# Feed-forward weights made tile by tile inside the feed-forwards, their tables inside the first attention

## The chip, the cores and the metric

One core of a Trainium2 chip runs the whole program. The metric is the device time of one execution in microseconds (us).

## The reference

Four sub-layers over 1024 tokens of width 512, each followed by a residual add and a layer norm. The change concerns the two feed-forwards; both are `down(silu(gate) * up)` with 1376 features.

```python
# first feed-forward: 4-bit weights, groups of 128 rows
W[i, j] = scale[g[i], j] * (nibble[i, j] - (zero[g[i], j] + 1))
# second feed-forward: each block of 64 weights rounded to a 16-entry code times the block's largest value
x = layernorm(x + attention0(x)); x = layernorm(x + ffn(x, W_gu, W_d))
x = layernorm(x + attention1(x)); x = layernorm(x + ffn(x, dq1, dq2, dq3))
```

## The kernel before

Products are kept accurate by splitting each operand into a high and a low fp32r part and running three matmuls (`product`). The first attention walks four groups of 16 steps, groups 1 and 2 in a hardware loop. Then `gptq_block` loads the packed weights, builds zero, scale and one-hot tables on VectorE, and makes all gate, up and down weights in 35 pieces: TensorE selects a row's zero and scale with one-hot matmuls, VectorE shifts, subtracts and multiplies. Only then does `ffn_block` run its 22 units (11 feature tiles of 128, for each of two token halves). After the second attention, which has stored its coded weights in DRAM, `nf4_block` loads and transposes them, ScalarE copies them out, and the second `ffn_block` follows. Blocks are separated by barriers, so a weight block must be finished before its feed-forward starts.

Of the kernel before, what the change touches and what calls it, by code (L numbers as in the profile page):

```python
# [7 lines left out]
F32 = mybir.dt.float32  # L8
# [8 lines left out]
P = 128  # L17
# [9 lines left out]
INTER = 1376  # L27
FT = 11
# [179 lines left out]
def l0_attention_block(nc, x, X, XT, CQ, KC, CV, signals, norm, normed, ident, ident_d, banks, w_down, lat_cos_d, lat_sin_d,  # L208
                       w_nr, w_ou, cos_d, sin_d, mask_d):

    NP = 2
    with ExitStack() as ctx:
# [13 lines left out]
        mask = sb("mask", [P, P], F32)  # L226
        mask_r, ident_r = sb("mask_r", [P, P], R32), sb("ident_r", [P, P], R32)
        straight, crossed = sb("straight", [P, 2, HALF], F32), sb("crossed", [P, 2, HALF], F32)
        probs = sb("probs", [P, 2, NP * 3 * P], F32)
        dip, total, share = sb("dip", [P, 2, 4], F32), sb("total", [P, 2, 4], F32), sb("share", [P, 2, 4], F32)  # L230
        LN = QL + LAT + ROPE
        lat_raw, lat_w = sb("lat_raw", [P, KT, LN], F32), pair("lat_w", [P, KT, LN])
        lat_cos, lat_sin = sb("lat_cos", [P, SEQ], F32), sb("lat_sin", [P, SEQ], F32)
        lat_straight, lat_cross = sb("lat_straight", [P, 2, HALF], F32), sb("lat_cross", [P, 2, HALF], F32)
# [8 lines left out]
        lat_landed, lat_w_hi, lat_w_ready = sem("lat_landed"), sem("lat_w_hi"), sem("lat_w_ready")  # L243
        lat_done, lat_hi, lat_crossed, lat_rotated = (sem("lat_done"), sem("lat_hi"), sem("lat_crossed"),
                                                      sem("lat_rotated"))
        lat_low, lat_ready = sem("lat_low"), sem("lat_ready")
        passed = {"pool": sem("passed_pool")}
# [49 lines left out]
        def _(sp):  # L297
            sp.dma_start(ident[:, :], ident_d).then_inc(ident_landed, 16)
            for i in range(TT // 2):
                sp.dma_start(X[:, 2 * i:2 * i + 2, :], x[2 * i * P:2 * (i + 1) * P, :]  # L300
                             .rearrange("(t p) d -> p t d", p=P)).then_inc(x_landed[i], 16)
                if i == 0:
                    sp.dma_start(lat_raw[:, :, :], w_down.rearrange("(k p) m -> p k m", p=P)).then_inc(lat_landed, 16)
            sp.dma_start(lat_cos[:, :], lat_cos_d).then_inc(lat_landed, 16)
            sp.dma_start(lat_sin[:, :], lat_sin_d).then_inc(lat_landed, 16)
            sp.dma_start(cos[:, :], cos_d).then_inc(tables, 16)
            sp.dma_start(sin[:, :], sin_d).then_inc(tables, 16)
            sp.dma_start(mask[:, :], mask_d).then_inc(tables, 16)
# [201 lines left out]
        def _(pe):  # L510
            def latents(units):

                for u in units:
                    at, h, rows = lat_units[u]
                    for k in range(KT):
                        last = product(pe, banks[u][0:rows, :], lat_w[:, k, at:at + rows],
# [170 lines left out]
        def _(dve):  # L687
            dve.memset(WUV.hi[:, :, 1, :].bitcast(F32), 0.0)
            dve.memset(WUV.lo[:, :, 1, :].bitcast(F32), 0.0).then_inc(blank, 1)
            dve.memset(crossed[0:LAT, :, :], 0.0)  # L690
            dve.memset(CQ.lo[QP:P, 1, :].bitcast(F32), 0.0)
# [6 lines left out]
            dve.tensor_copy(lat_w.hi[:, :, :], lat_raw[:, :, :]).then_inc(lat_w_hi, 1)  # L698
            dve.wait_ge(lat_w_hi, 1)
            dve.tensor_tensor(lat_w.lo[:, :, :], lat_raw[:, :, :], lat_w.hi[:, :, :].bitcast(F32), ALU.subtract)\  # L700
# [4 lines left out]
            dve.tensor_copy(mask_r[:, :], mask[:, :]).then_inc(tables_round, 1)  # L705
# [10 lines left out]
            def key_latents_rotated():  # L716
# [3 lines left out]
                for h in range(2):  # L720
                    dve.wait_ge(lat_done, 5 + h)
                    bank, row = banks[4 + h], lat_straight[:, h, :]
                    dve.tensor_tensor(two(row), two(bank[:, :]), wide(lat_cos[:, :]), ALU.mult)
# [8 lines left out]
            def key_value_latents_low():  # L732

                for h in range(2):
# [5 lines left out]
                                  CV.hi[:, :, LAT:2 * LAT].bitcast(F32), ALU.subtract).then_inc(lat_ready, 1)  # L740

            def body(g, first, last):
# [59 lines left out]
                if first:  # L802
# [7 lines left out]
                    key_value_latents_low()  # L810
                    for name in names[4:]:
                        rotate(name)
                for n in range(L0_STEPS):
# [768 lines left out]

def ffn_block(nc, tag, X, XT, ident, banks, WGU, WD, signals, flipped, norm, normed, out, stored):

    with ExitStack() as ctx:
# [9 lines left out]
        h_hi, h_lo, downed, added = sem("h_hi"), sem("h_lo"), sem("downed"), sem("added")  # L1595
        HT = TT // 2
        UNITS = 2 * FT
        late = range(TT - 2, TT)
        block = ctx.enter_context(nc.Block())

        def cells(u, i):

            m, s = u % FT, u % 2
            if i < 2:
                src = WGU[:, :, i * FT * P + m * P:i * FT * P + (m + 1) * P]
# [4 lines left out]

        @block.gpsimd
        def _(pool):
            def split_low(u, i):
                if u >= UNITS:
                    return
                src, hi, lo = cells(u, i)
                pool.wait_ge(part_hi[i], u + 1)
                pool.tensor_tensor(lo, src, hi.bitcast(F32), ALU.subtract).then_inc(part_lo[i], 1)  # L1618

            for u, i in ((0, 0), (0, 1), (1, 0), (1, 1), (0, 2)):  # L1620
                split_low(u, i)
            for u in range(UNITS):
                split_low(u + 2, 0)
                split_low(u + 2, 1)
                split_low(u + 1, 2)

        @block.scalar
        def _(act):
            def split_high(u, i):
# [3 lines left out]
                wait(act, (gated, upped, downed)[i], u - 1)  # L1633
                act.activation(hi, src, ACT.Copy).then_inc(part_hi[i], 1)  # L1634

            split_high(0, 0)
            for t in range(HT):
                high_tile(act, XT, banks[t], signals, flipped, t)
                if t == 1:
                    split_high(0, 1)  # L1640
            deviation(act, norm, normed - 1, 1, late)
            for u, i in ((1, 0), (1, 1), (0, 2)):
                split_high(u, i)
            for t in range(HT, TT):
                high_tile(act, XT, banks[t], signals, flipped, t)
            for u in range(UNITS):
# [417 lines left out]
```

## Time and profile before

| what | value |
| --- | --- |
| time, median of 3 (lowest to highest) | 2500.93 us (2497.93 to 2501.97) |
| profiled execution: its own time / its span | 2504.47 us / 2502.3 us |
| granted TensorE clock, mean of the span | 0.955 |
| busy: TensorE / VectorE / ScalarE / GpSimd | 91% / 71% / 58% / 63% |
| first `f_hidden` to the 22nd of the first feed-forward | 657.3 to 827.2 us, 8.1 us a unit |
| first product of the second feed-forward | 2305.35 us |

```profile
PE   7899999956999789999999999999999999987998
DVE  5677677749522489888888888888888888972132
PEclk8999999975899899999999999999999999998999
```

The three lines give, for 40 equal slices of the span (62.6 us each), the busy share of TensorE and of VectorE in tenths and the granted TensorE clock in tenths of full speed. The first feed-forward's weight stage lies in the slices 8 to 10 (counted from 0), the second's in slice 36.

### The profile page before, as it was taken

Reading aid. Unit: us, or ns where it says so; the run is one execution under the profiler, and the core shown is the slowest. Engines: PE = TensorE matmul, PEld = TensorE weight load, DVE = VectorE, ACT = ScalarE, POOL = GpSimd, SP = SyncE. Lnnn points to the kernel's source line nnn. Section 1 sums busy time; section 2 is a strip of 40 time slices with the busy share of each in tenths; the row PEclk is TensorE's granted clock in tenths of the full one; section 3 lists DMA queues with packets and bytes.
Section 4 is the critical chain, followed back from the end, with each engine's and each line's share of the span. In section 5 each row is a group of like instructions: output and inputs, shape, how many; then the busy total and the mean of one; then the engine's idle time right before and its main releaser. Section 6 shows DMA issues by size and latency. Waiting matters only on the chain. (4 is left out here: it accounts for less than half of the span.)

```text
span 2502.3 us, 44127 instructions
## 1 busy us (share of the span) xinstructions
PE 2282.1 (91%) x14117; PEld 2003.4 (80%) x14117; DVE 1771.3 (71%) x3132; ACT 1452.4 (58%) x3980; POOL 1576.2 (63%) x1336
## 2 busy tenths in 40 slices
PE   7899999956999789999999999999999999987998
PEld 5888888843788688888888888888888888876886
DVE  5677677749522489888888888888888888972132
ACT  2667676630333267676666676676676776664332
POOL 3575757300344487887878878778878788751542
PEclk8999999975899899999999999999999999998999
DMA  3110101010000210111111101101111111003000
GB/s 99 33 42 23 44 22 51 1 43 0 1 1 1 73 50 25 55 38 43 47 39 48 52 19 54 56 25 55 39 38 52 39 45 43 18 5 144 1 17 17
DMA packets 41348, 93.68 MB, mean 37 GB/s; under 512 B 4836, under 2 KB 6760, under 8 KB 39808
## 3 DMA queue, kind: packets, MB, share of 16 engines
q1 hardware_dynamic: 41092, 90.55, 11.0%
q8 instruction: 127, 2.08, 0.3%
q14 instruction: 129, 1.06, 0.1%
HBM read 79.78 MB, written 10.75 MB: 36 GB/s over the span
## 5 line engine op out<-in xcount | busy, mean ns | idle before, releaser
L1138 POOL TENSOR_TENSOR a_nf_acc<-a_nf_acc,a_nf_term 128x512 f32<-128x512 f32 (+1 forms) x416 | 589.4, 1417 | 141.2 <-ACT a_nf_term L1232 74.1
L1618 POOL TENSOR_TENSOR f_w_lo<-WGU,f_w_hi 128x512 fp32r<-128x512 f32 x88 | 115.0, 1308 | 347.5 <-ACT f_w_hi L1634 347.3
L1192 ACT ACTIVATE a_probs<-bank,a_dip 128x128 f32<-128x128 f32 (+1 forms) x512 | 208.7, 420 | 194.3 <-DVE a_dip L1473 194.3
L1201 ACT ACTIVATE a_probs<-a_probs,a_share 128x128 f32<-128x128 f32 (+1 forms) x512 | 192.2, 461 | 68.8 <-DVE a_share L1479 68.8
L1119 POOL TENSOR_TENSOR a_qk_lo<-a_straight,a_qk_hi 128x512 fp32r<-128x512 f32 (+1 forms) x160 | 197.0, 1235 | 36.9 <-ACT a_qk_hi L1178 36.9
L1543 DVE TENSOR_SCALAR a_nf_term<-a_nf_unit 128x512 f32<-128x512 f32 (+1 forms) x288 | 211.8, 780 | 3.4 <-DVE a_nf_unit L1526 0.6
L63 PE MATMUL bank<-a_wo_hi,a_ot_hi 128*128 128x512 f32 x512 | 211.9, 414 | 0.0
L1484 DVE TENSOR_TENSOR a_pt_lo<-bank,a_pt_hi 128x384 fp32r<-128x384 f32 x256 | 140.8, 550 | 90.5 <-ACT a_pt_hi L1209 89.8
L65 PE MATMUL bank<-a_wo_hi,a_ot_lo 128*128 128x512 f32 x512 | 200.9, 392 | 0.0
L64 PE MATMUL bank<-a_wo_lo,a_ot_hi 128*128 128x512 f32 x512 | 200.5, 392 | 0.0
L1178 ACT ACTIVATE a_qk_hi<-a_straight 128x512 fp32r<-128x512 f32 (+1 forms) x160 | 94.3, 589 | 175.0 <-DVE a_straight L1458 175.0
L1684 DVE TENSOR_TENSOR f_hidden<-bank,f_act_gate 128x512 f32<-128x512 f32 x44 | 30.5, 692 | 231.3 <-PE bank L65 213.7
L451 ACT ACTIVATE a_probs<-bank,a_dip 128x128 f32<-128x128 f32 (+1 forms) x256 | 104.3, 420 | 135.3 <-DVE a_dip L775 135.3
L1347 PE MATMUL bank<-ident,a_probs 128*128 128x128 f32 x768 | 134.2, 284 | 52.8 <-DVE a_pt_lo L1484 52.8
L63 PE MATMUL bank<-a_wvk_hi,XT_hi 128*128 128x320 f32 x512 | 171.4, 335 | 5.9 <-DVE a_crossed L1455 5.9
L371 POOL TENSOR_TENSOR a_straight<-a_straight,a_crossed 128x512 f32<-128x512 f32 x64 | 82.1, 1284 | 131.7 <-DVE a_crossed L758 131.7
L64 PE MATMUL bank<-a_wvk_lo,XT_hi 128*128 128x320 f32 x512 | 160.7, 314 | 0.0
L65 PE MATMUL bank<-a_wvk_hi,XT_lo 128*128 128x320 f32 x512 | 160.4, 313 | 0.0
L1347 PEld LDWEIGHTS bank<-ident,a_probs 128*128 128x128 f32 x768 | 86.1, 142 | 85.6 <-DVE a_pt_lo L1484 76.7
L1458 DVE TENSOR_TENSOR a_straight<-a_straight,a_crossed 128x512 f32<-128x512 f32 (+1 forms) x160 | 148.6, 929 | 5.5
L63 PE MATMUL bank<-a_pt_hi,a_vl_hi 128*128 128x256 f32 (+1 forms) x512 | 138.1, 270 | 11.4 <-DVE a_pt_lo L1484 11.3
L63 PE MATMUL bank<-XT_hi,a_wql_hi 128*128 128x256 f32 x512 | 144.0, 281 | 0.0
(251 smaller groups left out, 8470.3 us busy)
## 6 DMA issues: line engine op xcount, KB each, us to landing
a_raw<-in_l_o SPq DMA_DIRECT2D x64, 256.0 KB, 2.6
a_raw<-in_l_vk SPq DMA_DIRECT2D x32, 384.0 KB, 3.1
a_raw<-in_l_ql SPq DMA_DIRECT2D x32, 320.0 KB, 2.9
a_raw<-in_l_ou SPq DMA_DIRECT2D x32, 288.0 KB, 2.8
n_codes<-coded_w SPq DMA_DIRECT2D x8, 1056.0 KB, 12.8
a_raw<-in_l_nr SPq DMA_DIRECT2D x16, 384.0 KB, 3.0
a_nf_raw<-in_w_nf SPq DMA_DIRECT2D x24, 256.0 KB, 2.6
coded_w<-a_nf_acc SPq DMA_DIRECT2D x24, 256.0 KB, 2.0
```

Of the source, the lines that this page charges most:

```text
L63: pe.matmul(out, lh, rh, start=first, stop=False)
L64: pe.matmul(out, lh, rl, start=False, stop=False)
L65: return pe.matmul(out, ll, rh, start=False, stop=last)
L1119: pool.tensor_tensor(rope_cell(name, QK.lo), src, rope_cell(name, QK.hi).bitcast(F32), ALU.subtract)\
L1138: pool.tensor_tensor(acc, left, nf_term[:, i % CODE_RING, 0:w], ALU.add).then_inc(nf_added, 1)
L1192: act.activation(probs[:, n % 2, col:col + keys], bank[:, at:at + keys], ACT.Exp, bias=dip[:, n % 2, i:i + 1], accum_out=total[:, n % 2, i ...
L1201: ins = act.activation(cell, cell, ACT.Copy, scale=share[:, n % 2, i:i + 1])
L1347: last_ = pe.transpose(TURN[:, i * P:(i + 1) * P], probs[:, n % 2, col:col + P], ident[:, :])
L1458: dve.tensor_tensor(row, row, crossed[:, 0:n], ALU.add).then_inc(rope_sum, 1)
L1484: dve.tensor_tensor(PT.lo[:, at], TURN[:, 0:3 * P], PT.hi[:, at].bitcast(F32), ALU.subtract)\
L1543: dve.tensor_scalar(nf_term[:, i % CODE_RING, 0:w], nf_unit[:, 0:w], -BOUNDS[k], JUMPS[k], ALU.is_ge, ALU.mult).then_inc(nf_terms, 1)
L1618: pool.tensor_tensor(lo, src, hi.bitcast(F32), ALU.subtract).then_inc(part_lo[i], 1)
```

## The change

Both weight blocks are gone. The first attention's hardware loop is unrolled, and its VectorE program calls `prepare(n)` in each step: it builds the one-hot matrices and one stacked table (zeros, high and low parts of the scales), so that a selection of zero and of scale is one matmul each. `ffn_block` makes its weights itself, in thirds of a feature tile, two tiles ahead, within the first token half. Gate and up products have one bank each instead of two, and two banks are the ring in which weights are made. ScalarE splits one unit ahead instead of two.

```diff
         def groups(eng, body):
             body(0, True, False)
-            with eng.Fori(1, L0_GROUPS - 1) as g:
+            for g in range(1, L0_GROUPS - 1):
                 body(g, False, False)
             body(L0_GROUPS - 1, False, True)
...
+            sp.dma_start(q_odd[:, :], q["odd_shift"]).then_inc(q_landed, 16)
+            sp.dma_start(q_number[:, :], q["number"]).then_inc(q_landed, 16)
+            def indices():
+                sp.wait_ge(lat_ready, 1)
+                sp.dma_start(q_index[:, 0:KT * P], q["g_gu"].partition_broadcast(P)).then_inc(q_landed, 16)
+                sp.dma_start(q_index[:, KT * P:NG], q["g_d"].partition_broadcast(P)).then_inc(q_landed, 16)
+            def wide_scales():
+                sp.wait_ge(q_ready, 1)
+                sp.dma_start(q_wide[64:P, :], q["scale"][:, 0:2 * C]).then_inc(q_landed, 16)
+                sp.dma_start(packed[32:64, 0:344].rearrange("g (a w) -> g a w", a=2), q["z_gu"]).then_inc(q_landed, 16)
...
+            def words():
+                sp.wait_ge(q_ready, 3)
+                sp.dma_start(packed[:, :], q["q_gu"]).then_inc(q_landed, 16)
             def body(g, first, last):
                 at, place = span("pieces", first, last, g)
                 for _, name in l0_pieces(first, last):
+                    if first and name == ("OU", 3, 0, 0):
+                        indices()
+                    if first and name == ("NR", 2, 0, 1):
+                        wide_scales()
+                    if g == 1 and name == ("NR", 2, 0, 1):
+                        down_scales()
+                        words()
                     kind, i, h, ahead = name
...
+            linked = [0]
+            def link(ins):
+                ins.then_inc(q_chain, 1)
+                linked[0] += 1
+                dve.wait_ge(q_chain, linked[0])
+            def place_wrapped(at, n):
+                link(dve.tensor_scalar(place_of[:, at], q_index[:, at], 0.0, float(n), ALU.is_lt, ALU.mult))
+            def place_added(at):
+                link(dve.tensor_tensor(place_of[:, at], q_index[:, at], place_of[:, at].bitcast(F32), ALU.add))
+            def place_bounded(at, n):
+                link(dve.tensor_scalar(place_of[:, at], place_of[:, at].bitcast(F32), 0.0, float(n - 1), ALU.max, ALU.min))
+            def place_hot(at, i):
+                link(dve.tensor_scalar(hot[:, i, at], place_of[:, at].bitcast(F32), q_number[:, i:i + 1], None, ALU.is_equal))
...
+            def zeros_in_table(src, to):
+                link(dve.tensor_scalar(table[0:32, to], packed[0:32, src], 1.0, None, ALU.add))
+            def high_in_table(src, to):
+                link(dve.tensor_copy(table[64:P, to], q_wide[64:P, src]))
+            def low_in_table(src, to):
+                link(dve.tensor_tensor(table[96:P, to], q_wide[96:P, src], table[96:P, to].bitcast(F32), ALU.subtract))
+            def prepare(n):
+                gate_up, down = slice(0, KT * P), slice(KT * P, NG)
+                third = lambda i: slice(960 * i, min(960 * (i + 1), 2 * C))
+                own, below = slice(0, D), slice(2 * C, NQ)
+                if n == 2:
+                    dve.wait_ge(q_landed, 64)
+                    place_wrapped(gate_up, G1)
+                    place_added(gate_up)
+                elif n == 3:
+                    place_bounded(gate_up, G1)
+                    place_hot(gate_up, 0)
+                    place_hot(gate_up, 1)
+                elif n == 4:
+                    place_wrapped(down, G2)
+                elif n == 5:
+                    place_added(down)
+                    dve.sem_inc(q_ready, 1)
+                elif n == 6:
+                    place_bounded(down, G2)
+                elif n in (7, 8):
+                    place_hot(down, n - 7)
+                elif n == 10:
+                    dve.wait_ge(q_landed, 96)
+                    dve.memset(packed[0:32, :].rearrange("g (a c) -> g a c", a=2)[:, :, INTER:C], 0)
+                    wide_zeros(range(4))
+                elif n == 11:
+                    wide_zeros(range(4, 8))
+                elif n in (12, 13, 14):
+                    zeros_in_table(third(n - 12), third(n - 12))
+                elif n in (15, 16, 17):
+                    high_in_table(third(n - 15), third(n - 15))
+                elif n in (18, 19, 20):
+                    low_in_table(third(n - 18), third(n - 18))
+                    if n == 20:
+                        dve.sem_inc(q_ready, 1)
+                elif n == 22:
+                    dve.wait_ge(q_landed, 128)
+                    for i in range(8):
+                        ins = dve.tensor_scalar(packed[0:32, i:D:8], packed[32:64, 0:D // 8], 4 * i, 15,
+                                                ALU.logical_shift_right, ALU.bitwise_and)
+                    link(ins)
+                elif n == 23:
+                    zeros_in_table(own, below)
+                    high_in_table(own, below)
+                elif n == 24:
+                    low_in_table(own, below)
+                    dve.sem_inc(q_ready, 1)
+                elif n in (28, 29):
+                    dve.wait_ge(q_landed, 144)
+                    at = slice((n - 28) * C, (n - 27) * C)
+                    link(dve.tensor_scalar(packed[:, at], packed[:, at], q_odd[:, 0:1], None, ALU.logical_shift_right))
...
                     if not (first and n < 2):
                         out_low(n - 2)
+                    prepare(L0_STEPS * g + n)
                     if not (first and n < 1):
                         probs_low(n - 1, 1)
...
         gated, upped, silued, product_done = sem("gated"), sem("upped"), sem("silued"), sem("product_done")
         h_hi, h_lo, downed, added = sem("h_hi"), sem("h_lo"), sem("downed"), sem("added")
+        spread, made, loaded = sem("spread"), sem("made"), [sem(f"loaded{m}") for m in range(FT)]
         HT = TT // 2
         UNITS = 2 * FT
         late = range(TT - 2, TT)
+        GATE, UP, ring, OUT = banks[0], banks[1], banks[2:4], banks[4:8]
+        C = FT * P
+        THIRDS = 3
+        EACH = 2 if gptq else 1
+        rows_of = lambda m: P if gptq else min(P, INTER - m * P)
+        if gptq:
+            table, hot, packed, q_d, down_shift = gptq
+            packed_d, tail_shift = sb("packed_d", [P, 4, D], U32), sb("tail_shift", [P, 3], U32)
+            nib, diff = sb("nib", [P, 2, 256], U32), sb("diff", [P, 2, 256], F32)
+            nibbled, differed, shifted = sem("nibbled"), sem("differed"), sem("shifted")
+        else:
+            codes = sb("codes", [P, GROUPS * CODE_COLS], F32)
+            zeroed = sem("zeroed")
         block = ctx.enter_context(nc.Block())
         def cells(u, i):
             m, s = u % FT, u % 2
...
+        @block.sync
+        def _(sp):
+            if gptq:
+                sp.dma_start(packed_d[:, :, :], q_d).then_inc(loaded[0], 16)
+                sp.dma_start(tail_shift[:, :], down_shift).then_inc(loaded[0], 16)
+            else:
+                for m in range(FT):
+                    for at, g, col, n in code_ranges(m):
+                        sp.dma_start(codes[:, at:at + n], coded_w[g, :, col:col + n]).then_inc(loaded[m], 16)
+            if out is not None:
...
                 src, hi, _ = cells(u, i)
                 wait(act, (gated, upped, downed)[i], u - 1)
+                if u < FT:
+                    act.wait_ge(made, EACH * (THIRDS * u + (2 if gptq and i < 2 else i + 1)))
                 act.activation(hi, src, ACT.Copy).then_inc(part_hi[i], 1)
+            for t in range(HT):
+                high_tile(act, XT, OUT[t], signals, flipped, t)
             split_high(0, 0)
-            for t in range(HT):
-                high_tile(act, XT, banks[t], signals, flipped, t)
-                if t == 1:
-                    split_high(0, 1)
+            split_high(0, 1)
             deviation(act, norm, normed - 1, 1, late)
-            for u, i in ((1, 0), (1, 1), (0, 2)):
-                split_high(u, i)
-            for t in range(HT, TT):
-                high_tile(act, XT, banks[t], signals, flipped, t)
+            split_high(0, 2)
             for u in range(UNITS):
+                if u == 1:
+                    for t in range(HT, TT):
+                        high_tile(act, XT, OUT[t - HT], signals, flipped, t)
                 act.wait_ge(gated, u + 1)
                 wait(act, product_done, u - 1)
-                act.activation(act_gate[:, u % 2, :], banks[2 * (u % 2)][:, :], ACT.Silu).then_inc(silued, 1)
-                split_high(u + 2, 0)
+                act.activation(act_gate[:, u % 2, :], GATE[:, :], ACT.Silu).then_inc(silued, 1)
+                split_high(u + 1, 0)
+                split_high(u + 1, 1)
                 act.wait_ge(product_done, u + 1)
                 wait(act, downed, u - 1)
                 act.activation(H.hi[:, u % 2, :], hidden[:, u % 2, :], ACT.Copy).then_inc(h_hi, 1)
-                split_high(u + 2, 1)
                 split_high(u + 1, 2)
                 if u == FT + 1:
                     deviation(act, norm, normed, 0, range(HT))
...
+            def dequantise(m, third):
+                pair = range(2)
+                first = EACH * (THIRDS * m + third)
+                for i in pair:
+                    wait(dve, differed, first + i - 1)
+                    if third < 2:
+                        src, shift = both(packed, m), 4 * (2 * third + i)
+                        to = nib[:, i, :].rearrange("p (a c) -> p a c", a=2)
+                    else:
+                        at = slice(256 * i, 256 * i + 256)
+                        src, shift = (packed_d[:, 0, at], 4 * m) if m < 8 else (packed_d[:, m - 7, at], 0)
+                        to = nib[:, i, :]
+                    dve.tensor_scalar(to, src, shift, 15, ALU.logical_shift_right, ALU.bitwise_and).then_inc(nibbled, 1)
+                for i in pair:
+                    dve.wait_ge(nibbled, first + i + 1)
+                    dve.wait_ge(spread, first + i + 1)
+                    wait(dve, made, first + i - 1)
+                    dve.tensor_tensor(diff[:, i, :], nib[:, i, :], ring[i][:, 0:256], ALU.subtract).then_inc(differed, 1)
+                for i in pair:
+                    dve.wait_ge(differed, first + i + 1)
+                    if third < 2:
+                        halves = lambda x: x.rearrange("p (a c) -> p a c", a=2)
+                        dve.tensor_tensor(both(WGU[:, 2 * third + i, :], m), halves(diff[:, i, :]),
+                                          halves(ring[i][:, 256:512]), ALU.mult).then_inc(made, 1)
+                    else:
+                        dve.tensor_tensor(WD[:, m, 256 * i:256 * i + 256], diff[:, i, :], ring[i][:, 256:512],
+                                          ALU.mult).then_inc(made, 1)
+            def unturned(m, third):
+                index = THIRDS * m + third
+                bank, rows = ring[index % 2], rows_of(m)
+                dve.wait_ge(spread, index + 1)
+                if third < 2:
+                    dve.tensor_copy(WGU[:, :, third * C + m * P:third * C + (m + 1) * P],
+                                    bank[:, :].rearrange("p (k f) -> p k f", k=KT)).then_inc(made, 1)
+                else:
+                    if m == FT - 1:
+                        dve.wait_ge(zeroed, 1)
+                    dve.tensor_copy(WD[0:rows, m, :].rearrange("f (a p o) -> f a o p", a=2, o=2),
+                                    bank[0:rows, :].rearrange("f (a o p) -> f a o p", a=2, o=2)).then_inc(made, 1)
+            def make(m, third):
+                if m < FT:
+                    if gptq:
+                        dequantise(m, third)
+                    else:
+                        unturned(m, third)
+            if not gptq:
+                dve.memset(WD[:, FT - 1, :], 0.0).then_inc(zeroed, 1)
+            make(0, 0)
+            for t in range(HT):
+                low_tile(dve, XT, OUT[t], signals, flipped, t)
+            make(0, 1)
+            if gptq:
+                dve.wait_ge(loaded[0], 32)
+                for m in range(3):
+                    ins = dve.tensor_scalar(packed_d[:, m + 1, :], packed_d[:, m + 1, :], tail_shift[:, m:m + 1], None,
+                                            ALU.logical_shift_right)
+                ins.then_inc(shifted, 1)
+                dve.wait_ge(shifted, 1)
             measure(dve, X, norm, normed - 1, late)
             variance(dve, norm, normed - 1, late)
-            for t in range(HT):
-                low_tile(dve, XT, banks[t], signals, flipped, t)
+            make(0, 2)
             normalise(dve, X, norm, normed - 1, 1, late)
-            for t in range(HT, TT):
-                low_tile(dve, XT, banks[t], signals, flipped, t)
             for u in range(UNITS):
+                ahead = u + 2 if u < FT else FT
+                if u == 0:
+                    make(1, 0)
+                elif u == 1:
+                    for t in range(HT, TT):
+                        low_tile(dve, XT, OUT[t - HT], signals, flipped, t)
+                if u:
+                    make(ahead, 0)
                 dve.wait_ge(silued, u + 1)
                 dve.wait_ge(upped, u + 1)
                 wait(dve, h_lo, u - 1)
-                dve.tensor_tensor(hidden[:, u % 2, :], banks[2 * (u % 2) + 1][:, :], act_gate[:, u % 2, :], ALU.mult)\
+                dve.tensor_tensor(hidden[:, u % 2, :], UP[:, :], act_gate[:, u % 2, :], ALU.mult)\
                    .then_inc(product_done, 1)
+                if u:
+                    make(ahead, 1)
+                else:
+                    make(1, 1)
                 dve.wait_ge(h_hi, u + 1)
                 dve.tensor_tensor(H.lo[:, u % 2, :], hidden[:, u % 2, :], H.hi[:, u % 2, :].bitcast(F32),
                                   ALU.subtract).then_inc(h_lo, 1)
+                if u:
+                    make(ahead, 2)
+                else:
+                    make(1, 2)
+                    for third in range(THIRDS):
+                        make(2, third)
                 if u == FT:
...
+            def select(m, third):
+                for i in range(2):
+                    wait(pe, made, EACH * (THIRDS * m + third) + i - 1)
+                    if third < 2:
+                        k = 2 * third + i
+                        rows, cols = slice(k * P, (k + 1) * P), both(table[:, 0:2 * C], m)
+                    else:
+                        rows = slice((KT + m) * P, (KT + m + 1) * P)
+                        cols = table[:, 2 * C + 256 * i:2 * C + 256 * i + 256]
+                    pe.matmul(ring[i][:, 0:256], hot[:, 0, rows], cols, start=True, stop=True)
+                    pe.matmul(ring[i][:, 256:512], hot[:, 1, rows], cols, start=True, stop=True).then_inc(spread, 1)
+            def turn_codes(m, third):
+                index = THIRDS * m + third
+                bank, rows = ring[index % 2], rows_of(m)
+                if third == 0:
+                    pe.wait_ge(loaded[m], 16 * len(list(code_ranges(m))))
+                wait(pe, made, index - 1)
+                for k in range(KT):
+                    if third < 2:
+                        at = (2 * m + third) * D
+                        last = pe.transpose(bank[:, k * P:(k + 1) * P], codes[:, at + k:at + D:KT], ident[:, :])
+                    else:
+                        at = 2 * FT * D + k * INTER + m * P
+                        last = pe.transpose(bank[0:rows, k * P:(k + 1) * P], codes[:, at:at + rows], ident[:, :])
+                last.then_inc(spread, 1)
+            def make(m, third):
+                if m < FT:
+                    if gptq:
+                        select(m, third)
+                    else:
+                        turn_codes(m, third)
             def down(u):
                 m, h = u % FT, u // FT
                 pe.wait_ge(part_lo[2], u + 1)
@@ -1706,217 +1991,43 @@
                     pe.wait_ge(signals[2], TT * (flipped + 1))
                     wait(pe, added, HT * h)
                 for t in range(HT):
-                    last = product(pe, banks[4 + t][:, :], H[:, u % 2, t * P:(t + 1) * P], W[:, u % 2, 2, :],
+                    last = product(pe, OUT[t][:, :], H[:, u % 2, t * P:(t + 1) * P], W[:, u % 2, 2, :],
                                    m == 0, m == FT - 1)
                 last.then_inc(downed, 1)
-            for t in range(HT):
-                pe.wait_ge(norm["x_ready"], TT * (normed - 1) + t + 1)
-                turn_tile(pe, X, banks[t], ident, signals[0], t)
+            def into(u, i, bank, done):
+                at = slice(u // FT * HALF, (u // FT + 1) * HALF)
+                pe.wait_ge(part_lo[i], u + 1)
+                wait(pe, (silued, product_done)[i], u)
+                for k in range(KT):
+                    last = product(pe, bank[:, :], W[:, u % 2, i, k * P:(k + 1) * P], XT[:, k, at], k == 0, k == KT - 1)
+                last.then_inc(done, 1)
+            def turn_half(tiles):
+                for t in tiles:
+                    pe.wait_ge(norm["x_ready"], TT * (normed - 1) + t + 1)
+                    turn_tile(pe, X, OUT[t % HT], ident, signals[0], t)
+            make(0, 0)
+            turn_half(range(HT))
+            make(0, 1)
+            make(0, 2)
             pe.wait_ge(signals[2], TT * flipped + HT)
             for u in range(UNITS):
-                at = slice(u // FT * HALF, (u // FT + 1) * HALF)
+                ahead = u + 2 if u < FT else FT
                 if u == 1:
-                    for t in range(HT, TT):
-                        pe.wait_ge(norm["x_ready"], TT * (normed - 1) + t + 1)
-                        turn_tile(pe, X, banks[t], ident, signals[0], t)
-                wait(pe, product_done, u - 1)
-                for i, done in ((0, gated), (1, upped)):
-                    pe.wait_ge(part_lo[i], u + 1)
-                    for k in range(KT):
-                        last = product(pe, banks[2 * (u % 2) + i][:, :], W[:, u % 2, i, k * P:(k + 1) * P],
-                                       XT[:, k, at], k == 0, k == KT - 1)
-                    last.then_inc(done, 1)
+                    turn_half(range(HT, TT))
+                into(u, 0, GATE, gated)
+                make(ahead if u else 1, 0)
+                into(u, 1, UP, upped)
+                make(ahead if u else 1, 1)
                 if u:
                     down(u - 1)
+                make(ahead if u else 1, 2)
+                if u == 0:
+                    for third in range(THIRDS):
+                        make(2, third)
             down(UNITS - 1)
```

In the host's layout the scales and zeros are padded to 32 rows, with the scales twice (for the high and the low part).

## Rows read from the trace of the kernel before

**Rows 1.** Windows: length, busy of PE, PEld, DVE, ACT, POOL (instructions), clock, DMA, GB/s

```profile
0.00:530.00 530.00, 484.83 (x3429) 435.83 (x3430) 363.17 (x698) 330.25 (x1086) 290.50 (x340) 0.96 0.12 37
547.00:581.00 34.00, 2.63 (x6) 1.79 (x6) 22.12 (x42) 0.00 (x0) 0.00 (x0) 0.50 0.19 68
581.00:640.00 59.00, 51.57 (x100) 26.72 (x99) 56.32 (x104) 0.00 (x0) 0.00 (x0) 0.50 0.00 0
...
2266.00:2270.00 4.00, 1.30 (x6) 0.75 (x4) 2.60 (x6) 0.00 (x0) 0.00 (x0) 0.99 0.11 17
```

**Rows 2.** Timeline of TensorE: start, length, line, operation, tiles, shapes, count

```profile
2200.87 0.28 PE L65 MATMUL bank<-LQ_hi,a_wql_lo 128*128 128x256 f32 x1
2200.99 0.28 PE L63 MATMUL bank<-XT_hi,a_wql_hi 128*128 128x256 f32 x1
...
2300.91 2.16 PE L129 MATMUL bank<-ident,X 128*128 128x128 f32 x16 [0.96 <-PEq L1855]
```

**Rows 3.** Tile WGU, VectorE: durations ns min/median/max, first and last start, forms

```profile
L1833 DVE TENSOR_TENSOR WGU<-q_diff,bank x24: 420/686/687, 581.1 to 619.7; 128x512 f32<-128x512 f32 x20, 128x256 f32<-128x256 f32 x4
```

More of the change, by code:

```diff
@@ L208, in l0_attention_block @@
 def l0_attention_block(nc, x, X, XT, CQ, KC, CV, signals, norm, normed, ident, ident_d, banks, w_down, lat_cos_d, lat_sin_d,
-                       w_nr, w_ou, cos_d, sin_d, mask_d):
+                       w_nr, w_ou, cos_d, sin_d, mask_d, q, table, hot, packed):
     NP = 2
@@ L229, in l0_attention_block @@
         probs = sb("probs", [P, 2, NP * 3 * P], F32)
+        mask = probs[:, 0, 0:P]
         dip, total, share = sb("dip", [P, 2, 4], F32), sb("total", [P, 2, 4], F32), sb("share", [P, 2, 4], F32)
         LN = QL + LAT + ROPE
-        lat_raw, lat_w = sb("lat_raw", [P, KT, LN], F32), pair("lat_w", [P, KT, LN])
-        lat_cos, lat_sin = sb("lat_cos", [P, SEQ], F32), sb("lat_sin", [P, SEQ], F32)
-        lat_straight, lat_cross = sb("lat_straight", [P, 2, HALF], F32), sb("lat_cross", [P, 2, HALF], F32)
+        q_wide = packed[:, :].bitcast(F32)
+        lat_raw = q_wide[:, 0:KT * LN].rearrange("p (k n) -> p k n", k=KT)
+        lat_cos, lat_sin = (q_wide[:, KT * LN + i * SEQ:KT * LN + (i + 1) * SEQ] for i in range(2))
+        lat_w_hi, lat_w_lo = (hot[:, i, 0:KT * LN].rearrange("p (k n) -> p k n", k=KT) for i in range(2))
+        lat_straight, lat_cross = straight, crossed
+        C, G1, G2 = FT * P, Q_GROUPS[0], Q_GROUPS[1]
+        NQ, NG = 2 * C + D, KT * P + C
+        q_index, place_of = packed[:, 0:NG].bitcast(I32), XT.lo[:, :, :].rearrange("p k t -> p (k t)")[:, 0:NG]
+        q_odd, q_number = sb("q_odd", [P, 1], U32), sb("q_number", [P, 2], F32)
         lat_units = [(at, h, rows) for at, rows in ((0, P), (P, QL - P), (QL, P)) for h in range(2)]
@@ L515, in latents @@
                     for k in range(KT):
-                        last = product(pe, banks[u][0:rows, :], lat_w[:, k, at:at + rows],
+                        last = product(pe, banks[u][0:rows, :], (lat_w_hi[:, k, at:at + rows], lat_w_lo[:, k, at:at + rows]),
                                        XT[:, k, h * HALF:(h + 1) * HALF], k == 0, k == KT - 1)
@@ L690, in _ @@
             dve.memset(crossed[0:LAT, :, :], 0.0)
+            dve.memset(table[32:64, :].bitcast(F32), 0.0)
             dve.memset(CQ.lo[QP:P, 1, :].bitcast(F32), 0.0)
@@ L722, in key_latents_rotated @@
                     bank, row = banks[4 + h], lat_straight[:, h, :]
[L723 removed]
+                    dve.tensor_tensor(two(row), two(bank[:, :]), wide(lat_cos), ALU.mult)
                     dve.tensor_tensor(two(lat_cross[LAT:mid, h, :]), two(bank[mid:P, :]), wide(lat_sin[mid:P, :]),
@@ L1580, in _, with ffn_block @@
             groups(dve, body)
-def ffn_block(nc, tag, X, XT, ident, banks, WGU, WD, signals, flipped, norm, normed, out, stored):
+def ffn_block(nc, tag, X, XT, ident, banks, WGU, WD, signals, flipped, norm, normed, out, stored, gptq, coded_w):
     with ExitStack() as ctx:
@@ L1609, in cells, with both, code_ranges @@
             return src, hi, lo
+        def both(x, m):
+            return x.rearrange("p (i c) -> p i c", i=2)[:, :, m * P:(m + 1) * P]
+        def code_ranges(m):
+            wanted = [(2 * m * D, 2 * D)] + [(2 * FT * D + j * INTER + m * P, rows_of(m)) for j in range(4)]
+            for at, n in wanted:
+                while n:
+                    g, col = divmod(at, CODE_COLS)
+                    step = min(n, CODE_COLS - col)
+                    yield at, g, col, step
+                    at, n = at + step, n - step
+        @block.sync
[8 more added lines that the diff above has]
+            if out is not None:
+                sp.wait_ge(norm["x_ready"], TT * normed + HT)
+                sp.dma_start(out[0:HALF, :].rearrange("(t p) d -> p t d", p=P), X[:, 0:HT, :]).then_inc(stored, 16)
         @block.gpsimd
         def _(pool):
[L1613 to L1621, printed above, removed]
             for u in range(UNITS):
-                split_low(u + 2, 0)
-                split_low(u + 2, 1)
-                split_low(u + 1, 2)
+                for i in range(3):
+                    src, hi, lo = cells(u, i)
+                    pool.wait_ge(part_hi[i], u + 1)
+                    pool.tensor_tensor(lo, src, hi.bitcast(F32), ALU.subtract).then_inc(part_lo[i], 1)
         @block.scalar
```

249 lines of the change are left out of this document (54 added, 195 removed).

## The prediction

> Around the change TensorE bounds the kernel. In the first attention it is busy 484.8 of 530 us, VectorE 363.2 [rows 1]. The first weight stage is different: TensorE has 2.6 us of work in the 34 us in which VectorE spends 22.1 us on tables and indices, and the next 59 us run at half clock, each piece handed back and forth with VectorE [rows 1].
>
> Removed: 34 + 59 = 93 us, with the wait before it about 95. What comes back in the first feed-forward: eleven tiles of twelve 256-column products, 0.12 us each [rows 2], 132 x 0.12 = 15 us. Its start grows: the first gate product needs two thirds of tile 0 made and split, about 5 us, and unit 0 makes four thirds with no product between them, about 8. A third costs VectorE two TENSOR_TENSOR of 0.42 us for each of two half pieces [rows 3] plus the shifts, about 2.2 us; three of them and the unit's own 1.4 make 8.0, near 9 with signals, against 8.1 + 1.4 = 9.5 us of TensorE in a unit. That fits barely; 5 us for misses. The table work, about 22 us of VectorE, moves into the attention, whose VectorE is idle 31%; most of it hides, 6 us do not. Net 95 - 15 - 13 - 5 - 6 = 56 us.
>
> Second feed-forward: attention work ends at 2267.3 and the turns begin at 2300.91 [rows 1, 2], 33.6 us. Its 132 transposes stay on TensorE at 2.16 / 16 = 0.135 us, 18 us [rows 2]; the first codes still have to land and unit 0 has extra turns, 5 us. Net 10.
>
> Sum: 2501 - 56 - 10 = 2435 us.
>
> The strongest way to the other side is VectorE becoming the bound: if all 22 us lengthen the attention and each of eleven units runs 4 us longer on the chain of selecting, subtracting and multiplying, 66 us are gone and the time is 2501 us, or 2505 with a slower start.
>
> I predict 2435 us, range 2412 to 2460; faster by over 0.2% 0.95, within 0.2% 0.02, slower 0.03.

## The result and the profile after

The changed kernel takes 2438.72 us (median of 4, 2435.61 to 2439.6) against 2501.45 us before (median of 4): a ratio of 0.9745, 95% interval 0.9726 to 0.9765, or 63 us less. The profiled execution has a span of 2437.5 us against 2502.3.

The page's slices after, as the lines shown of before:

```profile
PE   7899999988998899998999999999999999987998
DVE  5788777767533798888887888888888888964322
PEclk8999999988999999999999999999999999998999
```

The gap of TensorE's clock is gone: the slices 8 to 10 had 7, 5 and 8 tenths before and have 8, 8 and 9 now. VectorE is busier in the slices 1 to 4, where most of the tables are now built.

Windows of the changed kernel, the columns of [rows 1]; they begin with the attention, then the start of the first feed-forward, its units 0 and 1, a stretch in which weights are made beside the products, and one of the second token half, where none are:

```profile
0.00:530.00 530.00, 484.87 (x3428) 435.63 (x3429) 394.66 (x748) 330.22 (x1086) 292.99 (x340) 0.96 0.15 44
...
541.00:554.00 13.00, 6.48 (x31) 5.76 (x30) 11.69 (x29) 3.44 (x6) 2.11 (x2) 0.74 0.24 81
...
565.00:585.00 20.00, 13.96 (x63) 12.17 (x64) 14.65 (x37) 5.53 (x11) 6.65 (x5) 0.68 0.00 1
...
604.00:653.00 49.00, 49.00 (x243) 40.97 (x242) 34.51 (x101) 14.53 (x25) 19.34 (x16) 1.00 0.00 1
662.00:762.00 100.00, 100.00 (x434) 80.82 (x433) 24.84 (x43) 36.55 (x61) 44.41 (x35) 1.00 0.00 1
```

The 93 us of [rows 1] in which TensorE idled or ran at half clock have become 13 us and, a little later, 20 us between units 0 and 1 in which TensorE is idle for 6. In the last two windows TensorE has no idle time at all, although VectorE is busy for 70% of the first of them (34.5 of 49 us). The units' pace stands in the timeline of ScalarE (start, length, line, operation; one row a unit):

```profile
565.25 0.61 ACT L1829 ACTIVATE f_h_hi<-f_hidden 128x512 fp32r<-128x512 f32 x1
585.00 0.63 ACT L1829 ACTIVATE f_h_hi<-f_hidden 128x512 fp32r<-128x512 f32 x1 [2.43 <-DVE f_hidden L1922]
594.75 0.63 ACT L1829 ACTIVATE f_h_hi<-f_hidden 128x512 fp32r<-128x512 f32 x1 [2.42 <-DVE f_hidden L1922]
...
662.64 0.63 ACT L1829 ACTIVATE f_h_hi<-f_hidden 128x512 fp32r<-128x512 f32 x1 [1.94 <-DVE f_hidden L1922]
670.99 0.63 ACT L1829 ACTIVATE f_h_hi<-f_hidden 128x512 fp32r<-128x512 f32 x1 [1.95 <-DVE f_hidden L1922]
```

9.77 us a unit while weights are made, 8.34 us after: 1.43 us for twelve selections, 0.119 us each, and nothing on top. The second feed-forward's units keep the same two paces. Units 0 and 1 of the first are the exception, 19.75 us apart. What TensorE waited for in the changed kernel, 520 to 780 us and then 2200 to 2440 us (us in total, times, longest):

```profile
PE bank L1959 <- DVE WGU L1865: 6.0, 4, 2.5
...
PE bank L1959 <- DVE WD L1868: 4.2, 1, 4.2
```

```profile
PE bank L1972 <- DMA f_codes<-coded_w: 6.9, 1, 6.9
```

Five instants of each trace cut the span into stages: the last output add of the first attention, the first gate product, the first product of the second attention, its last output add, and the last gated product of the second feed-forward. Each is the start of its row in the timeline, and an attention's last two adds share a row.

| stage (us) | before | after | change |
| --- | --- | --- | --- |
| first attention, to its last add | 543.2 | 542.2 | -0.9 |
| to the first gate product | 102.4 | 11.4 | -91.0 |
| to the second attention's first product | 200.9 | 227.6 | +26.7 |
| second attention, to its last add | 1420.9 | 1426.0 | +5.1 |
| to the second feed-forward's last gated product | 218.3 | 213.6 | -4.7 |
| rest | 16.7 | 16.7 | 0 |

Each column comes from one profiled execution. Seventeen executions of the kernel before took 2498.7 to 2507.8 us, and in four profiled kernels with the same first attention (the changed one and three of the experiments) its last add came at 540.0 to 543.1 us. So a difference of 2 or 3 us in one stage says little by itself.

Two rows ask for a cause: the first attention took in all the table work and did not grow, and the second attention, whose instructions are the same, grew.

### The profile page after: what moved, and what is told of

Its sections match the earlier page's. It is cut to its first block and busy times, and to the rows that moved or that the text cites. A ratio compares the mean times of both kernels' runs of the same rounds, so it can differ in the third digit from the quotient of the medians.

```text
span 2437.5 us, 43787 instructions
## 1 busy us (share of the span) xinstructions
PE 2246.6 (92%) x14144; PEld 1993.3 (82%) x14144; DVE 1797.1 (74%) x3270; ACT 1433.7 (59%) x3947; POOL 1577.7 (65%) x1336
## 5 line engine op out<-in xcount | busy, mean ns | idle before, releaser
L65 PE MATMUL bank<-a_wo_lo,a_ot_hi 128*128 128x512 f32 x512 | 200.9, 392 | 0.0
L1685 DVE TENSOR_SCALAR a_nf_term<-a_nf_unit 128x512 f32<-128x512 f32 (+1 forms) x288 | 193.5, 716 | 3.4 <-DVE a_nf_unit L1668 0.6
L1600 DVE TENSOR_TENSOR a_straight<-a_straight,a_crossed 128x512 f32<-128x512 f32 (+1 forms) x160 | 158.4, 990 | 5.5
L1922 DVE TENSOR_TENSOR f_hidden<-bank,f_act_gate 128x512 f32<-128x512 f32 x44 | 30.4, 692 | 175.6 <-PE bank L66 140.1
L64 PE MATMUL bank<-a_pt_hi,a_vl_hi 128*128 128x256 f32 (+1 forms) x512 | 137.6, 269 | 9.7 <-DVE a_pt_lo L1626 9.6
L64 PE MATMUL bank<-XT_hi,f_w_hi 128*128 128x512 f32 x352 | 141.8, 403 | 2.7 <-POOL f_w_lo L1799 2.7
```

Source lines behind the costliest of these rows:

```text
L64: pe.matmul(out, lh, rh, start=first, stop=False)
L65: pe.matmul(out, lh, rl, start=False, stop=False)
L1600: dve.tensor_tensor(row, row, crossed[:, 0:n], ALU.add).then_inc(rope_sum, 1)
L1685: dve.tensor_scalar(nf_term[:, i % CODE_RING, 0:w], nf_unit[:, 0:w], -BOUNDS[k], JUMPS[k], ALU.is_ge, ALU.mult).then_inc(nf_terms, 1)
```

## Experiment: the table work after the attention

```diff
-                    prepare(L0_STEPS * g + n)
...
                     add_output(L0_STEPS - 1)
+                    for step in range(30):
+                        prepare(step)
```

The loads of scales and words are queued behind the attention's own.

> The changed kernel, with the table work moved out of the attention's steps: all of it runs in one go when the attention's last output is added. Theory (what VectorE does beside a busy TensorE is nearly free, what it does alone is paid): the work takes about 24 us of VectorE in a row and about 11 us of waiting for three loads (scales, scales, the 1.4 MB of packed words), 35 us, and the attention's first group gets back about 6 us that the work costs it there. 2439 + 35 - 6 = 2468 us. Rival (the gain is that tables and selections are cheaper in their new form, where they stand matters little): not above 2450 us.

Measured: 2463.12 us, ratio 0.9841 (0.9825 to 0.9857), 24 us more than the changed kernel. TensorE's wait in front of its first selection, and three rows of VectorE's timeline in that wait, each with the load it waited for:

```profile
PE bank L1958 <- PEq L213: 37.5, 1, 37.5
```

```profile
544.85 0.11 DVE L851 MEMSET q_packed<- 32x64 uint32 x1 [3.00 <-DMA q_packed<-in_z_gu]
...
558.00 0.93 DVE L866 TENSOR_SCALAR q_packed<-q_packed 32x64 uint32<-32x64 uint32 x8 [2.74 <-DMA q_packed<-in_z_d]
...
566.45 1.94 DVE L878 TENSOR_SCALAR q_packed<-q_packed,a_q_odd 128x1408 uint32<-128x1408 uint32 x2 [5.88 <-DMA q_packed<-in_q_gu]
```

The way from the last add to the first gate product grew from 11.4 to 46.7 us, 35 as expected, of which 11.6 are these three loads. The attention's last add came at 532.4 us instead of 542.2, so it gave back 10 us, not 6 (8 to 11 against the four kernels that do the work inside). The rival (below 2450) falls.

## Experiment: all weights of the first feed-forward made before its units

```diff
             make(0, 2)
...
+            if gptq:
+                for m in range(1, FT):
+                    for third in range(THIRDS):
+                        make(m, third)
             for u in range(UNITS):
-                ahead = u + 2 if u < FT else FT
+                ahead = u + 2 if u < FT and not gptq else FT
```

The same on TensorE, and unit 0 makes none either.

> The changed kernel, with all weights of the first feed-forward made before its unit 0; the units make none. Theory (the gain of the first feed-forward is overlap): 30 thirds of a tile, 2.12 us each as in the changed kernel's unit 0, stand alone and add 64 us; the units fall back to 8.34 us and unit 0 loses its stalls, 27 us back. 2439 + 64 - 27 = 2476 us. Rival (the gain is the cheaper selection, two matmuls of 256 columns for a half piece instead of three of 512 for a piece, not the overlap): below 2450 us.

Measured: 2480.4 us, ratio 0.9909 (0.9894 to 0.9925), 42 us more than the changed kernel. The window in which the weights are made, and TensorE's two largest waits in 500 to 700 us:

```profile
553.00:618.00 65.00, 35.95 (x118) 27.42 (x119) 58.59 (x183) 1.91 (x2) 1.49 (x1) 0.50 0.00 1
```

```profile
PE bank L1965 <- DVE WGU L1865: 22.5, 21, 2.7
PE bank L1965 <- DVE WD L1868: 12.3, 10, 4.2
```

VectorE is busy 58.6 of 65 us, TensorE is at half clock and waits for it, as in the kernel before. From the attention's last add to the second attention's first product this kernel takes 278.7 us, the changed one 239.0. The rival (below 2450) falls: the cheaper selection is still there, and without the overlap 42 of the 63 us are lost.

## Experiment: the kernel before, first attention's loop unrolled

```diff
-            with eng.Fori(1, L0_GROUPS - 1) as g:
+            for g in range(1, L0_GROUPS - 1):
```

> The kernel before, with the first attention's hardware loop unrolled and nothing else changed. Theory (the loop's step from group 1 to group 2 costs the attention 5 to 6 us, and unrolling gives that back): the attention's last output is added near 538 us instead of 543.2, and the time is 2501 - 5.5 = 2496 us. Rival (unrolling is neutral, and the attention of the changed kernel was as long as before because the table work is free): the last add stays at 543 us and the time at 2501 us.

Measured: 2503.57 us, ratio 1.0003 (0.9994 to 1.0012): no difference. But the stages moved. The first attention's last add came at 532.7 us instead of 543.2, 10.5 us earlier; the second attention took 1430.7 us instead of 1420.9, and the stage behind it 221.3 instead of 218.3. The total is the rival's, the attention is the theory's, and neither had the loss behind it. What the loop's step costs is seen in the kernel before, first in TensorE's timeline at the step from group 1 to group 2, then in windows around it:

```profile
291.57 0.47 PE L63 MATMUL bank<-KC_hi,a_q_hi 128*128 128x128 f32 x1 [2.49 <-issue]
```

```profile
285.00:292.00 7.00, 4.33 (x33) 3.60 (x32) 3.70 (x9) 4.63 (x17) 5.23 (x8) 0.87 0.08 27
...
292.00:296.00 4.00, 4.00 (x21) 4.00 (x21) 1.02 (x2) 0.00 (x0) 1.98 (x3) 0.50 0.34 108
```

and in VectorE's output adds four steps apart, across that step of the loop, in the kernel before and then unrolled:

```profile
281.69 1.28 DVE L799 TENSOR_TENSOR X<-bank,X 128x512 f32<-128x512 f32 x2
...
318.12 1.28 DVE L799 TENSOR_TENSOR X<-bank,X 128x512 f32<-128x512 f32 x2
```

```profile
278.97 0.68 DVE L799 TENSOR_TENSOR X<-bank,X 128x512 f32<-128x512 f32 x1
...
310.02 0.68 DVE L799 TENSOR_TENSOR X<-bank,X 128x512 f32<-128x512 f32 x1
```

36.4 against 31.1 us. TensorE issues nothing for 2.5 us, and its clock is at 1.2 GHz for the 4 us that follow. The loop's step thus accounts for about 5 of the 10.5 us. The kernels were 2.7 us apart before it (281.69 against 278.97), 1.4 of them already at the first output add (110.7 against 109.3), and drew another 2.4 us apart behind it; for these other 5 us no cause is shown.

## Experiment: no table work at all

```diff
-                    prepare(L0_STEPS * g + n)
+                    if L0_STEPS * g + n in (2, 10, 22, 28):
+                        dve.wait_ge(q_landed, {2: 64, 10: 96, 22: 128, 28: 144}[L0_STEPS * g + n])
+                    if L0_STEPS * g + n in (5, 20, 24):
+                        dve.sem_inc(q_ready, 1)
```

> The changed kernel without the table work on VectorE inside the attention; its loads are still made and waited for, and the tables and the one-hot matrices are only set to zero, so the first feed-forward's weights come out as zeros. Theory (the table work costs the attention 6 us, nearly all in steps 10 and 11 where the zeros are unpacked): the attention's last output is added near 537 us instead of 542.2, and the time is 2439 - 5.5 = 2433 us. Rival (the work is hidden completely): the last add stays at 542 us and the time at 2439 us.

The kernel leaves the table work out: the loads are made and waited for, the tables and one-hot matrices are only set to zero.

Measured: 2429.6 us, ratio 0.9705 (0.9692 to 0.9718), 9.1 us less than the changed kernel; the last add came at 534.3 us. The table work costs the attention 8 us (6 to 9 against the four kernels with it). Nearly all of that falls in steps 10 and 11, as expected: the two stretches of four steps that hold them, from output add to output add, took 30.4 and 32.5 us with the work and 26.6 and 28.8 us without, 7.5 us together. Part of it is not the work's own length. In the changed kernel's timeline, step 10 (VectorE and GpSimd):

```profile
136.27 1.28 POOL L405 TENSOR_TENSOR a_wn_lo<-a_raw,a_wn_hi 128x512 fp32r<-128x512 f32 x1
136.29 1.41 DVE L813 TENSOR_SCALAR q_packed<-q_packed 32x256 uint32<-32x256 uint32 x1
...
137.52 1.30 POOL L420 TENSOR_TENSOR a_q_lo<-a_straight,a_q_hi 128x512 fp32r<-128x512 f32 x1
...
137.63 1.25 DVE L816 TENSOR_SCALAR q_packed<-q_packed 32x88 uint32<-32x88 uint32 x1
```

and what TensorE waited for right behind it:

```profile
139.53 0.39 PE L64 MATMUL bank<-a_pt_hi,CV_hi 128*128 128x256 f32 x1 [2.02 <-DVE a_pt_lo L926]
```

The same two operations of VectorE took 0.27 and 0.19 us in the kernel with the tables after the attention, where GpSimd was idle:

```profile
545.93 0.27 DVE L811 TENSOR_SCALAR q_packed<-q_packed 32x256 uint32<-32x256 uint32 x1
546.13 0.19 DVE L814 TENSOR_SCALAR q_packed<-q_packed 32x88 uint32<-32x88 uint32 x1
```

Step 11 shows the same pair again, and TensorE waited 2.3 us there.

## Experiment: the second feed-forward as before

```diff
-            ffn_block(nc, "f1_", X, XT, ident, banks, WGU, WD, signals, 3, norm, 3, out, stored, None, coded_w)
+            nf4_block(nc, ident, banks, WGU, WD, coded_w)
+            ffn_block_before(nc, "f1_", X, XT, ident, banks, WGU, WD, signals, 3, norm, 3, out, stored)
```

> The changed kernel, with the second feed-forward and its weight block as they were before. Theory (read from the two traces: from the second attention's end to the last gated product 218.3 us before, 213.6 us after): that stage takes 218.3 us again, and the time is 2439 + 5 = 2444 us. Rival (the forecast's term: 33.6 us of serial stage against 18 us of transposes and 5 us of start): the second feed-forward's part is worth 10 us, 2449 us.

Measured: 2442.32 us, ratio 0.9759 (0.9745 to 0.9772). The intervals of this kernel and of the changed one overlap, so the total alone tells no more than "not 10 us". The stage does: 217.8 us from the attention's last add to the last gated product, against 213.6. In the profiles the five kernels with the new second feed-forward took 212.4 to 214.0 us there, the three with the old one 217.8 to 221.3. The second feed-forward's part is worth 4 to 5 us.

## Experiment: the second attention's loop unrolled too

```diff
-            with eng.Fori(1, GROUPS - 1) as g:
+            for g in range(1, GROUPS - 1):
```

> The changed kernel, with the second attention's hardware loop unrolled as well. Theory (each step of that loop leaves TensorE without instructions, 9.4 us in five places in the changed kernel against 8.1 us before, and that is where unchanged code ran 5 us longer): the attention takes about 1414 us from its first output-weight product to its end instead of 1426, and the time is 2439 - 12 = 2427 us. Rival (the 5 us lie elsewhere in the attention, and the loop's steps are hidden): 1426 us and 2439 us.

Measured: 2438.35 us, ratio 0.9742 (0.9728 to 0.9756), the same as the changed kernel; the attention took 1428.4 us. The largest waits of TensorE inside that attention, in the kernel before, the changed one, the one with only the first loop unrolled, and this one:

```profile
PE bank L1347 <- DVE a_pt_lo L1484: 51.0, 41, 4.0
...
PE bank L63 <- issue: 8.1, 5, 1.7
```

```profile
PE bank L1489 <- DVE a_pt_lo L1626: 49.7, 45, 4.0
...
PE bank L64 <- issue: 9.4, 5, 2.1
```

```profile
PE bank L1347 <- DVE a_pt_lo L1484: 46.0, 43, 3.9
...
PE bank L63 <- issue: 14.6, 5, 3.4
```

```profile
PE bank L1489 <- DVE a_pt_lo L1626: 59.1, 47, 3.8
```

The idle time at the loop's five steps is gone, and the wait for `a_pt_lo`, the low part of the attention weights that VectorE makes, grew by as much. My theory falls: in this attention the loop's steps cost nothing that isn't taken back by the next wait. The two waits together hardly differ in the four kernels either: 59.1, 59.1, 60.6 and 59.1 us.

The difference is in TensorE's busy time. This attention in the kernel before, the changed one and the one with only the first loop unrolled (columns as in [rows 1]):

```profile
846.00:2267.00 1421.00, 1323.03 (x8728) 1199.08 (x8728) 1199.09 (x2071) 948.03 (x2597) 1110.73 (x862) 0.98 0.13 41
```

```profile
781.00:2207.00 1426.00, 1325.95 (x8728) 1198.63 (x8728) 1194.20 (x2071) 946.91 (x2597) 1111.47 (x863) 0.98 0.13 41
```

```profile
834.50:2265.00 1430.50, 1332.72 (x8728) 1206.96 (x8728) 1201.85 (x2070) 947.74 (x2597) 1110.75 (x863) 0.97 0.13 41
```

For the same 8728 instructions TensorE was busy 1323.0, 1326.0 and 1332.7 us and idle 98.0, 100.1 and 97.8. By the traces' clock records it ran at 1.2 GHz for 47.9, 49.3 and 75.0 us of the stage. So in the third kernel the extra 9.8 us go with 27 us more at the lower clock and not with waiting. No run changed the clock alone, so this is read and not tested. For the 5.1 us between the first two the clock gives no reason; about 3 us of them are busy time and 2 idle time. The eight profiled kernels took 1420.9 to 1430.7 us for this stage, one execution each, so how much of that is the program and how much the single execution stays open.

## Why the time came out where it was forecast

The forecast was 2435 us (2412 to 2460); the time is 2438.7. The main cause of the 63 us is the one it named: before, the first feed-forward's weights were made while TensorE had nothing else, and now they are made beside its products, and their tables beside the attention's. The time between the first attention's end and the first gate product fell from 102.4 to 11.4 us, and the units gave back 26.7. Two runs show that it is the overlap. With all weights of that feed-forward made ahead of its units, in the new and cheaper way, the kernel took 2480.4 us: in the 65 us in which they were made VectorE was busy for 58.6, and TensorE, busy for 36.0, ran at a granted clock of 0.50 (1.2 GHz). With the table work put behind the attention instead of inside it, the kernel took 2463.1 us. That total and forecast lie only 3.7 us apart is partly luck: two terms were missed by about 5 us each the costly way and one by 7 us the other way. Point by point:

- **About 95 us removed, 5 us of longer start.** 90 forecast, 91.0 measured. It was read off the windows of the kernel before in which TensorE idled or ran at half clock.
- **132 selections of 0.12 us, 15 us.** Right: a unit that makes weights takes 9.77 us, one that makes none 8.34, so twelve selections cost 1.43 us. The forecast took 8.1 us for a unit, an average that holds a first gap of 3.1 us; every later gap was 8.34 before the change too.
- **5 us for misses, 8 us for the four thirds of unit 0.** The sum held, the shares did not. No unit from the second on missed anything: in 49 us of them TensorE was busy for 49.0 and VectorE for 34.5, which is 6.9 us in a unit of 9.77 (the forecast had 8.0). Units 0 and 1 cost about 12: 26.7 less 1.43 us for each of eight units and 2.9 us for the 24 selections of unit 0. After the first gate product TensorE waited 7.8 us in four places for weights being made, and over the 20 us between the first and the second unit its granted clock was 0.68; the rest of the 12 us was not taken apart.
- **22 us of table work, 6 us of it don't hide.** The 22 us were right: put behind the attention, the work kept VectorE busy for 22.2 us. The 6 us missed twice, in opposite directions. The work costs the attention 8 to 10 us: without it the attention ended at 534.3 us, with it put behind at 532.4, against 542.2. (Three more profiled kernels with this same attention ended it at 540.0 to 543.1, so the cost is known to about 2 us.) About 7.5 us of it lie where VectorE unpacks the 4-bit zeros of the weights: two stretches of four steps took 30.4 and 32.5 us with the work and 26.6 and 28.8 without. Its worst part is eight short shifts in a row in each of two steps, each row ending in two operations that took 1.41 and 1.25 us instead of 0.27 and 0.19, over the same time as two GpSimd instructions of 1.28 and 1.30 us; TensorE waited 2.0 and 2.3 us for what stood behind them. The forecast had no term for another line of the diff, which unrolled the attention's hardware loop. Unrolling alone ended the attention at 532.7 instead of 543.2 us, 10.5 us sooner; about 5 of them lie at the loop's one step back, where TensorE issued nothing for 2.49 us and then ran at 1.2 GHz, and for the rest no cause is shown. The two cancel to -0.9 us.
- **The second attention.** Silently assumed to stay as it was, and worth +5.1 us. Its instructions are the same, and it took 1420.9 us before and 1426.0 after. With only the first attention's loop unrolled it took 1430.7, which together with 3 us behind it ate that unrolling's gain: 2503.6 us against 2502.7. I held TensorE's idle time at the steps of this attention's own loop for the cause (8.1, 9.4 and 14.6 us in the three kernels). With that loop unrolled too this idle time was gone, the attention still took 1428.4 us and the kernel 2438.4. In the 1430.7 us TensorE was busy 9.7 us longer than in the 1420.9 for the same 8728 instructions, and it ran at 1.2 GHz for 75.0 us against 47.9: there the loss goes with the clock. For the changed kernel (49.3 us at 1.2 GHz) the cause of the 5.1 us is open, and with one profiled execution of each kernel it may in part be chance.
- **Second feed-forward: 33.6 - 18 - 5 = 10 us.** 4.7 measured, and 4.2 in the stage when the second feed-forward alone was put back as before (2442.3 us). The transposes cost 132 x 0.119 = 15.7 us, less than the 18 of the forecast. The 5 us for the landing of the first codes and for unit 0 were 13 (33.6 - 15.7 - 4.7): TensorE still waited 6.9 us for the first codes, about as long as before (7.2), since the loads can start only after the attention's block has ended. The first product came 14.0 us after the attention's last add. Before, it had come 4.4 us after the start of the input's transposes, which the forecast took as the new start. The other waits of unit 0 were for weights being made.

So the step of the sum that fell is the second feed-forward's start (13 us, not 5). The first attention's term came out 7 us too high, because 8 to 10 us of cost met 10.5 us of an unrolling that had no term. In the profiled spans the differences to the forecast are -6.9 us (first attention), -1.0 (start of the first feed-forward), -1.3 (its units), +5.1 (second attention) and +5.3 (second feed-forward), +1.2 together: the spans differ by 64.8 us where 66 were forecast. The medians of the times differ by 62.7 us; the profiled execution of the kernel before was itself 3 us above its median.

The way in which the change could have gained nothing was that VectorE becomes the bound. It did not: VectorE was busy for 70% of the units that make weights. Its price was also too high as worked out, since its 66 us stood on top of a sum that already held 6 and 5 us for the same things; in their place they give 2490 us and not 2501.

"SBUF — State Buffer" in the Trainium skill, section "Who interferes with whom", says that `tensor_scalar` of VectorE can, when its operands meet certain conditions, run in a mode that takes the port pair it shares with GpSimd, and that whichever of the two issues first holds it for its whole instruction. By that rule the two short shifts stood behind one GpSimd instruction each; the trace agrees, with GpSimd starting at 136.27 and VectorE at 136.29 and both ending near 137.6, and then again from 137.52 and 137.63 to near 138.9.

## What to carry to other kernels

A serial stage in which one engine feeds a mostly idle TensorE is worth most of its length once it is cut into pieces that fit the slack of TensorE-bound units: of 102.4 us, 11.4 stayed as a start and 26.7 came back in the units. For such a cut, compare the feeder's work per unit (6.9 us here) with the unit's length (9.77), and look for the cost in the first units, where several pieces have no product beside them. Give every line of a diff a term of its own, the harmless ones too, and check where stages end and not only the total: a loop unrolled in passing ended its stage 10.5 us sooner, about what the new work cost there, although unrolling it alone left the kernel's time as it was. What the runs suggest but none tried: beside a chain that TensorE waits for, spread short SBUF operations of VectorE one by one instead of in rows, and away from GpSimd's.

## What the runs showed of the hardware

- At one step of a hardware loop TensorE issued nothing for 2.49 us, then ran at a granted clock of 0.50 (1.2 GHz) for the next 4 us; four steps of the attention across it took 36.4 us with the loop and 31.1 without.
- The same 8728 TensorE instructions of the second attention took 1420.9 to 1430.7 us in eight kernels, one profiled execution each. Between these two TensorE was busy 9.7 us longer and ran at 1.2 GHz for 75.0 us instead of 47.9. It idled at the loop's five steps for 8.1 to 14.6 us; with the loop unrolled that idle time was gone, its wait for a VectorE result inside the steps had grown from 49.7 to 59.1 us, and the attention was no shorter (1428.4 us).
- A VectorE shift of 32x88 elements took 0.19 us with GpSimd idle and 1.25 us beside a GpSimd instruction of 1.30 us.
- Transposes of 128x128 and 256-column products cost the same in a busy stream, 0.119 us each: twelve of either lengthened a unit from 8.34 to 9.77 us.
